# Two fused adapter and expert layers: the bias as scalar operand, first products copied last, token blocks in one transfer

**Trace summary.** The page is one execution under the profiler, slowest core; times in us unless marked ns, Lnnn a source line. Parts: engine busy times, 40 slices in busy tenths (PEclk is TensorE's granted clock), DMA queues, the critical chain, the costliest instruction groups (busy, mean ns, idle before and its releaser), DMA issues.

```text
span 722.8 us, 9229 instructions
## 1 busy us (share of the span) xinstructions
PE 696.6 (96%) x3332; PEld 603.3 (83%) x3332; DVE 416.4 (58%) x660; ACT 218.1 (30%) x391; POOL 265.1 (37%) x214
## 2 busy tenths in 40 slices
PE   5999999959999999999999999998799999999998
PEld 5999998748888887888899999987588887788886
DVE  6475596767645465741474485695783354674423
ACT  6243243524122043210324244352442111441200
POOL 0364033233292242283125344023236535033820
PEclk9999999989999999999999999999899999999999
DMA  8254764992689842657742754598746888326633
GB/s 325 60 188 135 236 228 147 348 330 105 205 248 330 285 145 88 202 162 229 269 174 74 261 185 133 180 327 269 272 167 206 290 279 273 116 90 205 203 114 116
DMA packets 74626, 148.15 MB, mean 205 GB/s; under 512 B 8404, under 2 KB 37972, under 8 KB 74582
## 3 DMA queue, kind: packets, MB, share of 16 engines
q1 hardware_dynamic: 73046, 145.47, 60.7%
q0 software_dynamic: 1536, 2.10, 1.0%
HBM read 98.42 MB, written 47.32 MB: 202 GB/s over the span
## 4 chain that ended last, share of the span: by engine, by line
PE 83%; SPq 6%; DMA 4%; DVE 4%; issue 1%; ACT 1%; ACTq 0%
PE ps L455 25%; PE ps L456 25%; PE ps L457 25%; PE ps L530 4%; PE ps L579 2%; DMA w_raw<-in_w 2%; DVE f_hl L884 2%; SPq L293 2%; DMA bwr_scratch<-bwr 1%; DMA e_raw<-in_ext 1%; SPq L333 1%; SPq L326 1%; SPq L314 1%; PE ps L561 1%; PE ps L551 1%
## 5 line engine op out<-in xcount | busy, mean ns | idle before, releaser
L455 PE MATMUL ps<-x_hl,a_hl 128*128 128x512 f32 x448 | 176.3, 394 | 2.0 <-DMA a_hl<-form_scratch 1.9
L456 PE MATMUL ps<-x_hl,a_hl 128*128 128x512 f32 x448 | 175.1, 391 | 0.0
L457 PE MATMUL ps<-x_hl,a_hl 128*128 128x512 f32 x448 | 175.0, 391 | 0.0
L455 PE MATMUL ps<-e_hl,w_hl 128*128 128x388 f32 (+1 forms) x432 | 148.5, 344 | 8.7 <-DVE w_hl L884 7.3
L456 PE MATMUL ps<-e_hl,w_hl 128*128 128x388 f32 (+1 forms) x432 | 147.4, 341 | 0.0
L457 PE MATMUL ps<-e_hl,w_hl 128*128 128x388 f32 (+1 forms) x432 | 147.4, 341 | 0.0
L455 PEld LDWEIGHTS ps<-x_hl,a_hl 128*128 128x128 f32 x448 | 84.5, 189 | 20.0 <-DMA a_hl<-form_scratch 2.2
L457 PEld LDWEIGHTS ps<-x_hl,a_hl 128*128 128x128 f32 x448 | 84.5, 189 | 17.9
L456 PEld LDWEIGHTS ps<-x_hl,a_hl 128*128 128x128 f32 x448 | 84.5, 189 | 17.4
L455 PEld LDWEIGHTS ps<-e_hl,w_hl 128*128 128x128 f32 x432 | 82.1, 190 | 11.7 <-DVE w_hl L884 7.9
L456 PEld LDWEIGHTS ps<-e_hl,w_hl 128*128 128x128 f32 x432 | 82.3, 191 | 0.1
(11 more groups left out here) (109 smaller groups left out, 989.2 us busy)
## 6 DMA issues: line engine op xcount, KB each, us to landing
a_hl<-form_scratch SPq DMA_DIRECT2D x112, 512.0 KB, 4.3
form_scratch<-f_hl SPq DMA_DIRECT2D x56, 512.0 KB, 5.7
x_raw<-in_xT SPq DMA_DIRECT2D x32, 256.0 KB, 5.9
x_raw<-x_scratch SPq DMA_DIRECT2D x32, 256.0 KB, 6.1
e_raw<-in_ext SPq DMA_DIRECT2D x14, 580.0 KB, 9.0
w_raw<-in_w SPq DMA_DIRECT2D x14, 512.0 KB, 3.7
x_scratch<-x_raw SPq DMA_DIRECT2D x16, 256.0 KB, 2.8
out_T<-x_raw SPq DMA_DIRECT2D x16, 256.0 KB, 3.0
```

Source lines behind the costliest of these rows:

```text
L455: nc.tensor.matmul(dst, w_hi, m_hi, start=start, stop=False, skip_group_check=again)
L456: nc.tensor.matmul(dst, w_hi, m_lo, start=False, stop=False, skip_group_check=again)
L457: return nc.tensor.matmul(dst, w_lo, m_hi, start=False, stop=stop, skip_group_check=again)
```

**Timings so far.**

| | before |
|---|---|
| device time, median of 3 | 724.78 us |
| profiled execution, its own time | 724.43 us |
| its span | 722.8 us |
| TensorE (PE) busy | 696.6 us, 96% |
| VectorE (DVE) busy | 416.4 us, 58% |
| ScalarE (ACT) busy | 218.1 us, 30% |
| GpSimd (POOL) busy | 265.1 us, 37% |
| mean DMA rate | 205 GB/s |
| x_raw loads | 64 transfers of 256 KB |

**Computes.**

```python
def cond(x, W, bias, A, B, scale, ids):          # one adapter of rank 16 for each sequence
    low = x @ A[ids].T
    return x @ W.T + bias + scale[ids] * (low @ B[ids].T)

def ffn(x, W, b, W_router, lora_A, lora_B):      # 8 experts of rank 16, the best 2 of each token
    w = normalized_top2(softmax(x @ W_router.T))
    return x @ W.T + b + 2.0 * ((w * (x @ lora_A)) @ lora_B)

x = x + ffn0(cond0(x))
x = x + ffn1(cond1(x))                           # ffn1 has no b
```

**Change tried.** The bias is no longer a row of the table. TensorE multiplies `acc` tile by tile with ones, so that it comes as columns (one value per partition); VectorE copies them to `bias_sb`, and the additions that read the results from PSUM take a column as scalar operand. The router's part of the bias goes to partition 32 by a matmul with `pick_sb`, and VectorE copies it to `rlog`. At a layer's first super-block ScalarE copies W1 to `u2` after h, the exponential and the B22 casts. Token blocks are loaded in one transfer of 1 MB, but for B11 of a layer's first super-block. `lb_raw` is loaded ahead of the tokens.

```diff
@@ load_x (SyncE)
+                if s == 0 and tb == 0:
+                    for k in range(half * KH, half * KH + KH):
...
+                sp.dma_start(x_raw[:, tb, half * KH:half * KH + KH, :],
+                             src_of[l][half * HALF:half * HALF + HALF, cols].rearrange("(k p) t -> p k t", p=P)
+                             ).then_inc(d_xb[block], 16)
@@ SyncE, start of a layer
+                sp.wait_ge(S["w0_lo"], RT * (l + 1))
+                sp.dma_start(lb_raw[:, 1, :], lb[l]).then_inc(S["d_lb"], 16)
                 load_x(l, 0, B11)
                 load_x(l, 0, B21)
...
                 load_x(l, 0, B12)
-                sp.wait_ge(S["bias_r_done"], l + 1)
-                sp.wait_ge(S["bias_lo"], NOB * (l + 1))
-                for tb in range(2):
-                    for hl in range(2):
-                        sp.dma_start(stack[tb][ONES_ROW + hl:ONES_ROW + hl + 1, :].bitcast(f32),
-                                     bias_hl[:, hl, 0:D + ER].bitcast(f32)).then_inc(S["d_bias_rows"], 16)
-                    sp.dma_start(rlog[tb][LOW:LOW + 1, :], bias_r[:]).then_inc(S["d_bias_rows"], 16)
@@ bias (TensorE)
-                for ob, (o, n) in enumerate(OB):
-                    nc.tensor.matmul(ps[0:1, fold_bank(1, ob), 0:n], ones_sb[:], acc[:, o:o + n],
-                                     start=True, stop=True).then_inc(S["pe_bias"], 1)
+                bank = fold_bank(1, 0)
+                for m in range(KT + 1):
+                    nc.tensor.matmul(ps[:, bank, m:m + 1], acc[:, m * P:(m + 1) * P], ones_sb[:],
+                                     start=True, stop=True)
+                nc.tensor.matmul(ps[0:LOW + 1, bank, 2 * NE:3 * NE], pick_sb[:], acc[:, D + ER:EXT],
+                                 start=True, stop=True).then_inc(S["pe_bias"], 1)
@@ ScalarE, super-blocks
                     x_split(l, g, B12)
-                    keep_w1(l, g, 0)
                     if s == 0:
-                        keep_w1(l, g, 1)
                         inner(g, 0)
                         top_exp(g, 0)
                         x_split(l, g, B22)
+                        keep_w1(l, g, 0)
+                        keep_w1(l, g, 1)
                     else:
+                        keep_w1(l, g, 0)
                         inner(g, 0)
@@ VectorE
+            def result(dst, bank, k, rest_of_sum):
+
+                return nc.vector.scalar_tensor_tensor(dst, ps[:, bank, :], bias_sb[:, k:k + 1], rest_of_sum,
+                                                      op0=ALU.add, op1=ALU.add)
...
-                add(raw_of(B11, m), ps[:, BANK_C11[m], :], raw_of(B11, m)).then_inc(S["out_done"], 1)
+                result(raw_of(B11, m), BANK_C11[m], m, raw_of(B11, m)).then_inc(S["out_done"], 1)
...
-                    if s == 0:
-                        dve.wait_ge(S["d_bias_rows"], 96 * (l + 1))
                     routing(g, 0)
```

More of the change, by code:

```diff
@@ L29 @@
 SROWS = RHI + 2 * NE
-ONES_ROW = 3 * LOW
-STACK = ONES_ROW + 2
+STACK = 3 * LOW
 HALF = D // 2
@@ L90, in fused_layers @@
         sem_names = (
-            "d_ids d_const d_w0h d_w0a d_w0b d_lb d_adapt_a d_b d_scale d_b0 d_b1 d_bw d_bias_rows "
+            "d_ids d_const d_w0h d_w0a d_w0b d_lb d_adapt_a d_b d_scale d_b0 d_b1 d_bw "
             "w0h_hi w0h_lo w0_hi w0_lo ep_hi ep_lo e_hi e_lo lb_hi lb_lo acc_zero acc_half acc_done "
             "p_copied px_hi px_lo form_sum form_hi form_lo "
-            "bw_hi bw_lo bwr_done bias_hi bias_lo bias_r_done router_cols ones_done mul_done "
+            "bw_hi bw_lo bwr_done bias_done bias_r_done router_cols ones_done mul_done "
             "pe_unit pe_brow pe_bias pe_s pe_hx pe_h pe_logit pe_gate pe_m pe_out "
@@ L109, in fused_layers @@
         d_ep = [ctx.enter_context(nc.semaphore(f"d_ep{i}")) for i in range(NOB)]
-        d_x = [ctx.enter_context(nc.semaphore(f"d_x{i}")) for i in range(2 * KT)]
+        d_xk = [ctx.enter_context(nc.semaphore(f"d_xk{i}")) for i in range(KT)]
+        d_xb = [ctx.enter_context(nc.semaphore(f"d_xb{i}")) for i in range(4)]
         d_form = [ctx.enter_context(nc.semaphore(f"d_form{j}")) for j in range(NM)]
@@ L166, in fused_layers @@
         a_raw = place("a_raw", [P, BATCH, KT, R], f32)
-        hg_at = at[0]
         hg_hl = place("hg_hl", [P, 2, 2, CH], f32r)
@@ L170, in fused_layers @@
         gates = place("gates", [P, TT, ER], f32, at[0] - CH * 4)
-        bias_hl = place("bias_hl", [1, 2, EXT], f32r, hg_at)
-        assert hg_at + 2 * EXT * 4 <= at[0]
         h_sb = place("h_sb", [P, CH], f32)
@@ L184, in fused_layers @@
         bwr = place("bwr", [P, NE], f32)
-        bias_r = place("bias_r", [1, NE], f32)
+        pick_sb = place("pick_sb", [P, LOW + 1], f32)
+        bias_sb = place("bias_sb", [P, KT + 1], f32)
         b0_sb = place("b0_sb", [P, KT], f32)
@@ L213, in freed, with tokens_in @@
             return (nbytes - 1) // E_TILE + 1
+        def tokens_in(eng, g, block, k):
+            l, s = g // SUPER, g % SUPER
+            if s == 0 and block in (B11, B21):
+                eng.wait_ge(d_xk[CHUNK_OF[block][1] * KH + k], 16 * (l + 1))
+            else:
+                eng.wait_ge(d_xb[block], 16 * (l + 1 if block in (B11, B21) else g + 1))
         RAW_TILE, SPLIT_TILE = CH * 4, 2 * CH * 4
@@ L299, in load_x @@
                 g, c = SUPER * l + s, 2 * s + tb
-                for k in range(KH):
-                    kk = half * KH + k
-                    if s == 0:
-                        n = freed((tb * KT + kk + 1) * RAW_TILE)
-                        sp.wait_ge(S["pe_brow"], (KT - 1) * l + n)
-                        sp.wait_ge(S["acc_done"], KT * (l + 1))
[L306 to L315, removed]
+                cols = slice(c * CH, (c + 1) * CH)
+                if s == 0 and tb == 0:
+                    for k in range(half * KH, half * KH + KH):
+                        sp.wait_ge(S["pe_brow"], (KT - 1) * l + freed((k + 1) * RAW_TILE))
+                        sp.wait_ge(S["acc_done"], KT * (l + 1))
+                        sp.dma_start(x_raw[:, 0, k, :], src_of[l][k * P:(k + 1) * P, cols]).then_inc(d_xk[k], 16)
+                    return
+                if s == 0:
+                    sp.wait_ge(S["pe_brow"], (KT - 1) * l + freed((KT + half * KH + KH) * RAW_TILE))
+                    sp.wait_ge(S["acc_done"], KT * (l + 1))
+                elif block in (B11, B12):
+                    for k in range(KH):
+                        sp.wait_ge((d_c11, d_c12)[tb][k], 16 * g)
+                else:
+                    sp.wait_ge(S[("r21_done", "c22_done")[tb]], KH * g)
+                sp.dma_start(x_raw[:, tb, half * KH:half * KH + KH, :],
+                             src_of[l][half * HALF:half * HALF + HALF, cols].rearrange("(k p) t -> p k t", p=P)
+                             ).then_inc(d_xb[block], 16)
             def load_ring(l, s, n):
@@ L404, in _ @@
                     load_ring(l, 0, n)
-                sp.wait_ge(S["w0_lo"], RT * (l + 1))
-                sp.dma_start(lb_raw[:, 1, :], lb[l]).then_inc(S["d_lb"], 16)
                 for s in range(SUPER):
@@ L545, in logits @@
                 pe.wait_ge(d_stack[tb], 64 * (g + 1))
-                pe.wait_ge(S["d_bias_rows"], 96 * (l + 1))
+                pe.wait_ge(S["bias_r_done"], 2 * (l + 1))
                 nc.tensor.matmul(ps[:, H_BANK, :], stack[tb][:, D:D + ER], low_mv[tb][:], start=False,
@@ L594, in _ @@
                     if s == 0:
-                        pe.wait_ge(S["bias_lo"], NOB * (l + 1))
-                        pe.wait_ge(S["bias_r_done"], l + 1)
+                        pe.wait_ge(S["bias_done"], l + 1)
+                        pe.wait_ge(S["bias_r_done"], 2 * (l + 1))
                         pe.wait_ge(S["bwr_done"], l + 1)
@@ L719, in x_split @@
                 for k in ks:
-                    act.wait_ge(d_x[tb * KT + half * KH + k], 16 * (g + 1))
+                    tokens_in(act, g, block, k)
                     if s == 0:
@@ L826, in _ @@
                 x_split(l, g, B21)
[L827 to L831, removed]
                 act.wait_ge(S["form_lo"], NM * (KH * l + KH - 1))
@@ L1001, in adapters @@
                 dve.wait_ge(S["low_hi"], u + 1)
-                sub(low_mv[tb][2 * LOW:ONES_ROW, :], sx[0:LOW, :],
+                sub(low_mv[tb][2 * LOW:STACK, :], sx[0:LOW, :],
                     low_mv[tb][0:LOW, :].bitcast(f32)).then_inc(S["low_lo"], 1)
@@ L1039, in gated @@
                 dve.wait_ge(S["pe_gate"], u + 1)
-                nc.vector.tensor_tensor(hg[:], ps[:, H_BANK, :], h_sb[:], ALU.mult).then_inc(S["hg_done"], 1)
+                nc.vector.scalar_tensor_tensor(hg[:], h_sb[:], bias_sb[:, KT:KT + 1], ps[:, H_BANK, :],
+                                               op0=ALU.add, op1=ALU.mult).then_inc(S["hg_done"], 1)
                 dve.wait_ge(S["hg_hi"], u + 1)
                 sub(hg_hl[:, tb, 1, :], hg[:], hg_hl[:, tb, 0, :].bitcast(f32)).then_inc(S["hg_lo"], 1)
+            def result(dst, bank, k, rest_of_sum):
```

(28 more changed lines are left out.)

**Predicted.** TensorE, busy 96% of the span, was taken to set the end. Gates 11.8, weight tile 1.9 and clock 4.8 sum to 18.5 us, less 2 us for unsplit B22: predicted 708.3 us, 8 in 10 between 703 and 715.

**After the run.** Change in run time: -0.61%.

The changed kernel takes 721.22 us (median of 8 runs, 719.89 to 722.32), the kernel before 725.12 us beside it (8 runs, 722.66 to 726.64). The ratio is 0.9939, with a 95% interval of 0.9918 to 0.9959: about 4 us faster, where 16.5 us were forecast. The profiled execution took 721.21 us, of which the trace covers 719.5 us.

A forecast was written before the change was run, and what follows sets the result against it.

The forecast's parts named there:

- 13.7 us off TensorE's waits: At each layer's first super-block: the wait for the gates (11.8 us) and most of that for the weight tile (1.9) go.
- The gates were held up by ScalarE's copies behind the store to bwr_scratch: First super-block: ScalarE sat 9.15 us before copies into u, delaying h and the exponential; reordering should remove 11.8 us.
- I take off 2 us: Second block's routers: they now come when B22 may not be split yet, with DMA nearly full; 2 us less gain.
- bounded the risk by B22's landing: Slower case: B22 in one transfer lands late, its splits hold routers and W2 some 4 us more; 728 us, slower 0.03.
- Stack, ring and B22 go out over 4 us earlier: Layer start on SyncE: without bias transfers (4.0 us) and with four issues merged, these loads go out over 4 us earlier.
- the wait for a weight tile, 1.9 us: First super-block: TensorE waits once for a weight tile; most of the 1.9 us should go, the sum takes it whole.
- Merging four issues into one: Loads issued by SyncE: merging, with the bias transfers taken out, sends stack, ring and B22 out over 4 us earlier.
- Low clock after the stops, 4.8 us to be won back: TensorE after each stop: clock 0.67 for 6.2 us and 0.59 for 6.9 us, 2.0 + 2.8 us of full speed lost.
- Bias products on TensorE count as nothing: Bias products on TensorE: ten in place of three, counted as no cost.
- Additions with a scalar operand are free: VectorE's additions from PSUM: counted as nothing, same length of operand, and VectorE is 58% busy.

**Why the prediction was wrong.**

The prediction was 708.3 us (703 to 715), measured were 721.2 us. The direction was right, the size was not. The main cause: with the wait for the gates gone, VectorE splits the token block B22 (the last of the four blocks that a layer starts with) at the same time as GpSimd computes T3, the difference B22 - B12. Beside each other VectorE's four subtractions take 6.34 us, alone 2.50 us, and TensorE's routers wait for them. With GpSimd's T3 held back until the splits were done, and nothing else changed, the kernel took 712.1 us in place of 721.2.

Two stretches, one in each layer, from the bias products to the first W2 product, hold all of the difference between the two profiled executions. The forecast took 13.7 us off TensorE's waits there, put 2 us back, and took 4.8 us off for the clock. In the profiled executions the waits fell by 5.0 us (13.8 to 8.8), and TensorE's own work took 2.0 us more (83.1 to 85.1).

- **The gates were held up by ScalarE's copies behind the store to bwr_scratch.** Right as to what releases them. With only ScalarE's order changed in the kernel before (the copies last), TensorE no longer waits for the gates (11.8 us before), and with the old order put back in the changed kernel 10.3 us of that wait return. But the copies are not all of it: in the kernel before, VectorE's last steps from the exponential to the gates ran beside T3 as well, and took 5.0 us in each layer, against 1.8 us after the change. No run holds T3 back in the old order, so what that alone would give is open.
- **The term that failed: "I take off 2 us" for routers that come before B22 is split.** From the transposes of the gates to W2 the changed kernel takes 6.6 us more than the kernel before, over both layers, and 11.1 us more than the same kernel with T3 held back (16.17 and 14.36 us, against 9.73 us in each layer). Some 9 us of that are the collision's; the rest is that B22 landed 2.9 us later in the first layer of that execution. The forecast had bounded the risk by B22's landing. What counted was the split itself. The late gates of the kernel before had kept the two engines apart, wholly in the first layer and mostly in the second, since GpSimd was through with T3 when VectorE got to the splits. Removing the wait for the gates brought them together on TensorE's path. With T3 held back the changed kernel took 712.1 us and the kernel before with ScalarE's new order 710.2 us; without that edit they took 721.2 and 720.3 us.
- **The collision's rule.** The Trainium skill, page "SBUF — State Buffer", section "Who interferes with whom", says that a VectorE instruction with two inputs in SBUF contends with a GpSimd instruction that reads SBUF. The trace agrees: 1.6 us for each subtraction beside GpSimd, 0.6 us alone, and the same for the splits of block B12 beside GpSimd's sum T1 (6.29 us for the four in the changed kernel).
- **Stack, ring and B22 go out over 4 us earlier, so they are there earlier.** The first half was right, the second wrong. In the first layer B22 was issued 4.1 us earlier, and its first cast began at 155.76 us, while before its first tile was there by 152.54 us. The DMA engines were busy throughout (share 1.03 to 1.04), and the earlier issue only lengthened the way to landing (13.4 us, against a median of 6.3 us for the smaller transfers before). One layer could be chance, but over all kernels it is the same: in the three that store the bias rows by DMA, B22's first transfer goes out 25.0 us after the bias products, in the five that don't 20.4 us, and in both groups the first tile is there after 31.1 us (means of six and of ten layers). In the first layer the logits came 2.1 us later (146.10 against 143.96 us), with a new wait of 1.7 us, and of the wait for a weight tile, 1.9 us, which the sum had taken off whole, 1.0 us stayed.
- **Merging four issues into one was counted as a help.** It was a cost, the second largest miss: with four transfers of 256 KB for each block, all else as changed, the kernel took 715.1 us.
- **Low clock after the stops, 4.8 us to be won back.** Nothing came back. In the changed kernel the granted clock over both stretches is 0.90 and 0.92, as low as before (0.93 and 0.90): there are still stops, now six short ones at the routers. With T3 held back it is 0.96 in both, and what is missing there is the stretch behind the bias products (8.57 us at 0.80 in each layer).
- **Bias products on TensorE count as nothing.** Not quite: their own time is nearly the same (2.06 us for eighteen matmuls of one column and 0.23 us for two of eight, against 2.11 us for the six before), but the clock fell behind them in the second layer, which cost 1.5 us (last section). The new form of the bias as a whole still gained: the kernel before with ScalarE's new order and this form took 716.4 us, with the order alone 720.3 us.
- **Additions with a scalar operand are free.** Right as to TensorE. Their mean went from 688 to 747 ns, and outside of the two stretches the span is the same, 625.6 against 625.9 us.

What stays open: through which wait the merged transfers cost their 6 us. With four transfers B12's first tile was cast about 3 us sooner after the bias products (18.1 and 17.1 us, against 21.4 and 20.0), but TensorE waited for it in neither kernel. Of that kernel's four executions, those of 712.85 and 713.50 us were granted a mean clock of 0.995, those of 716.65 and 717.77 us 0.989 and 0.990, and the trace is of the last. No run has both four transfers and T3 held back, so the two gains can't be added up. What releases the logits at 146.10 us wasn't separated either; the stack's transfers took 8.7 us to land there (median), against 4.4 us before.

**What to carry to other kernels.**

When a late wait is taken away, look at what it had kept apart: two engines that ran one after the other may now run at once, and slow each other just where the bottleneck engine waits. Let the one whose result isn't needed yet wait for the other. An earlier issue into DMA engines that are already full need not bring data earlier: here 4.6 us earlier in the issue were nothing at the landing. And a profile of one execution is held against that execution's own time, not against the median, before its stretches are compared.

**What the runs showed of the hardware.**

TensorE's clock fell without a stop. In the changed kernel, first and second layer (windows, columns as above):

```profile
122.54:129.58 7.04, 7.04 (x49) 6.97 (x49) 5.79 (x12) 4.00 (x8) 0.00 (x0) 1.00 1.01 343
475.99:484.56 8.57, 8.57 (x49) 8.51 (x48) 5.78 (x12) 4.00 (x8) 0.00 (x0) 0.80 1.06 363
```

Both hold the bias products and the same matmuls of the fold behind them, TensorE is busy throughout, and the second grants 0.80. Its timeline shows where (start us, us, instruction):

```profile
475.99 2.06 PE L473 MATMUL ps<-ones_sb,acc 128*128 128x1 f32 x18
477.98 0.23 PE L475 MATMUL ps<-acc,pick_sb 128*33 128x8 f32 x2
...
478.78 0.44 PE L456 MATMUL ps<-e_hl,w_hl 128*128 128x388 f32 x1
479.02 0.53 PE L457 MATMUL ps<-e_hl,w_hl 128*128 128x388 f32 x1
...
482.45 0.34 PE L456 MATMUL ps<-e_hl,w_hl 128*128 128x384 f32 x1
```

And the window within it:

```profile
478.90:482.20 3.30, 3.30 (x12) 3.30 (x11) 1.52 (x4) 1.14 (x2) 0.00 (x0) 0.50 1.08 385
```

From 478.9 to 482.2 us a matmul of 388 columns takes 0.53 us where it took 0.34 us, and the clock granted is 0.50, the lower of its two levels, 1.2 GHz. In the five kernels with one-column bias products this stretch took 8.56 or 8.57 us in six of ten layers and 7.04 us in the other four; in the three kernels that form the bias as a row it took 6.92 us in all six. So behind this form of the bias products the clock fell more often than not, with no gap in the engine's work, and that cost 1.5 us each time (8.57 - 7.04). What decides in which layer it falls isn't shown; it fell in the second layer of all five kernels, and in the first of one.
